# First cross attention: ScalarE copies a pair's sums out of PSUM, VectorE inverts them, GpSimd multiplies

**Profile.** How to read it: one execution, slowest core, us unless ns; L and a number is a source line. 1 busy time by engine, 2 the same in 40 slices (tenths; PEclk the granted TensorE clock), 3 DMA queues, 4 the chain that set the end, 5 groups by cost and what they waited for, 6 DMA issues and landing times. The chain is left out here.

```text
span 1326.4 us, 32802 instructions
## 1 busy us (share of the span) xinstructions
PE 993.1 (75%) x12748; PEld 810.5 (61%) x12748; DVE 749.5 (57%) x2060; ACT 576.3 (43%) x1141; POOL 620.1 (47%) x809
## 2 busy tenths in 40 slices
PE   8956887878757369999963879999999964119730
PEld 4433556666546159999962868888888853115420
DVE  3656689888677843333337744556565534752215
ACT  2334445555322047777748224554555550005310
POOL 0004365655433247777645534455565220066863
PEclk9987899999865569999985869999999986558765
DMA  9102100000001001111133200011100010002324
GB/s 389 51 1 86 49 26 25 25 25 2 2 16 48 1 21 49 47 47 48 47 73 112 105 23 7 22 41 41 41 26 19 19 34 16 0 12 38 44 28 132
DMA packets 42360, 61.01 MB, mean 46 GB/s; under 512 B 5330, under 2 KB 34517, under 8 KB 40801
## 3 DMA queue, kind: packets, MB, share of 16 engines
q1 hardware_dynamic: 31968, 45.78, 10.0%
q0 software_dynamic: 10240, 13.12, 4.7%
HBM read 44.21 MB, written 15.20 MB: 45 GB/s over the span
## 5 line engine op out<-in xcount | busy, mean ns | idle before, releaser
L989 DVE TENSOR_REDUCE x_peak<-ps 128x4 f32<-128x308 f32 x256 | 110.6, 473 | 118.4 <-PE ps L872 118.2
L697 POOL TENSOR_TENSOR x_d<-x_r,x_m 128x648 f32<-128x648 f32 x64 | 106.0, 1657 | 85.0 <-DVE x_m L560 85.0
L870 PE MATMUL ps<-x_kB,x_qT 32*128 32x256 f32 x512 | 131.3, 436 | 1.4 <-issue 0.8
L896 PE MATMUL ps<-x_qT,x_kB 32*128 32x128 f32 (+1 forms) x1280 | 125.3, 316 | 0.1
L1746 DVE TENSOR_TENSOR tile_h<-tile_g,ps 128x512 f32<-128x512 f32 x72 | 49.5, 688 | 120.5 <-PE ps L1692 120.5
L149 POOL TENSOR_SCALAR veps<-mv 128x4 f32<-128x4 f32 x64 | 16.9, 264 | 215.1 <-DVE mv L144 215.0
L1104 ACT ACTIVATE x_pT<-ps 128x512 f32<-128x512 f32 x128 | 76.3, 597 | 68.7 <-PE ps L893 68.2
L896 PEld LDWEIGHTS ps<-x_qT,x_kB 32*128 32x128 f32 (+1 forms) x1280 | 96.8, 187 | 2.5 <-issue 2.5
L648 ACT ACTIVATE x_pT<-ps 128x768 f32<-128x768 f32 x64 | 51.9, 811 | 102.0 <-PE ps L494 101.9
L1773 POOL DMA_INDIRECT moe_y<-tile_y,rt_dst x72 | 73.1, 1015 | 47.4 <-issue 30.9
L1759 POOL DMA_INDIRECT tile_x<-moe_rows,rt_src x72 | 70.5, 979 | 27.4 <-issue 21.0
(11 more groups left out here) (357 smaller groups left out, 2674.1 us busy)
## 6 DMA issues: line engine op xcount, KB each, us to landing
x_ctx<-ctx_win SPq DMA_DIRECT2D x8, 768.0 KB, 4.2
x_ctx<-ctx_rep SPq DMA_DIRECT2D x8, 720.0 KB, 4.1
moe_y<-moe_y SPq DMA_DIRECT2D x16, 256.0 KB, 3.7
expert_w<-w_T SPq DMA_DIRECT2D x3, 1024.0 KB, 11.2
x_T_sb<-x_T SPq DMA_DIRECT2D x2, 1024.0 KB, 7.8
x_tok_sb<-x_tok SPq DMA_DIRECT2D x1, 2048.0 KB, 14.1
expert_w<-gate_T SPq DMA_DIRECT2D x1, 2048.0 KB, 20.7
expert_w<-up_T SPq DMA_DIRECT2D x1, 2048.0 KB, 24.8
```

What stands on the lines that cost most here:

```text
L697: e.tensor_tensor(c_d[:, u % 2, :, :, 0:WIN], windows(u), c_m[:, u % 2, :].unsqueeze(1).unsqueeze(3).broadcast_to([P, 3, 8, WIN]), ALU.sub ...
L870: e.matmul(to[:, :, 0:64].rearrange("p j (t k) -> p j t k", t=2), q_g, first, start=True, stop=True)
L896: e.matmul(ps[0:rows_T, 2 + g, at * S:(at + 1) * S], keys_of(a_kB[:, G % 2, i, :], g, T), a_qT[32 * g:32 * g + 32, G % 2, i * S:(i + 1) * ...
L989: e.tensor_reduce(a_peak[:, b % 2, g, 4 * att:4 * att + 4], ps[:, QUERY_BANKS[u % 3], 0:4 * SK].rearrange("p (j k) -> p j k", j=4), AX.X, ...
```

**Timings so far.**

| what | value |
|---|---|
| median of three executions | 1325.78 us (1323.86 to 1329.84) |
| profiled execution, its span | 1328.18 us, 1326.4 us |
| busy over the span: TensorE, VectorE, ScalarE, GpSimd | 75%, 57%, 43%, 47% |
| busy in 250 to 280 us: TensorE, VectorE, ScalarE, GpSimd | 24.15, 24.83, 18.10, 17.93 us of 30 |
| VectorE busy in the six stretches of 30 us from 160 to 340 us | 24.83 to 27.71 us each |
| granted TensorE clock in the same stretches | 0.94 to 1.00 |
| VectorE idle before masked (L543), before add_up (L169) in the stage | 12.9 us, 11.0 us, both until TensorE |
| GpSimd's 128x512 addition (L719) | 1271 ns mean |

**Computes.**

```python
q = decoder_output @ wq_w + wq_b
k = encoder_output @ wk_w + wk_b
v = encoder_output @ wv_w + wv_b
...
score = jnp.einsum('bhqd,bhkd->bhqk', q, k) / jnp.sqrt(jnp.asarray(KEY_SIZE, dtype=jnp.float32))
score = score * mask
score = jnp.where(score == 0, jnp.float32(NEG_INF), score)
alignment = jax.nn.softmax(score, axis=-1)
context = jnp.einsum('bhqk,bhkd->bhqd', alignment, v)
context = context.transpose(0, 2, 1, 3).reshape(b, -1, H * KEY_SIZE)
heads = context @ wo_w + wo_b
```

**Modification.** The sums and numerators of a pair are copied by ScalarE from PSUM into a new SBUF tile c_sums, which frees the bank; VectorE inverts the sums from there; GpSimd multiplies the numerators by the inverse, after shifted(2b). The copy stands in ScalarE's program behind exponentials(2b-1), and the bias step contexts(m) moves behind exponentials(2b).

```diff
--- before.py
+++ after.py
@@ -404,7 +404,7 @@
 
 
 
-        X = signals("x0", "full7 free7 scored sc_free negated peak soft turned exped val_full val_free raw cT biased "
+        X = signals("x0", "full7 free7 scored sc_free negated peak soft turned exped val_full val_free raw sums_in cT biased "
                     "init zeroed shift")
         x0_scope = ExitStack()
         x0_in = [signal("x0_even_landed"), signal("x0_odd_landed")]
@@ -418,6 +418,7 @@
         c_m = sb("x0_m", [P, 2, 8], scope=x0_scope)
         c_d = sb("x0_d", [P, 2, 3, 8, 32], scope=x0_scope)
         c_pT = sb("x0_pT", [P, 2, 4, 3, S], scope=x0_scope)
+        c_sums = sb("x0_sums", [P, 2, 2, 2, S], scope=x0_scope)
         c_over = sb("x0_over", [P, 2, S], scope=x0_scope)
         c_raw = sb("x0_raw", [P, 2, 2, S], scope=x0_scope)
         c_cT = sb("x0_cT", [P, 2, GN], scope=x0_scope)
@@ -445,7 +446,7 @@
                     USE7[job_] = len(USE7)
 
 
-        X_END = (len(USE7), len(USE7), *[NU] * 7, NB, NB // 2, NB // 2, NB // 2, NG, 2, 2, 2 * NG)
+        X_END = (len(USE7), len(USE7), *[NU] * 7, NB, NB // 2, NB // 2, NB // 2, NB // 2, NG, 2, 2, 2 * NG)
 
         def x0_tensor(e):
             def job7(what, G):
@@ -501,7 +502,7 @@
                 if i == 0:
                     e.wait_ge(X.free7, USE7["V2", G] + 1)
                 if b >= 2 and b % 2 == 0:
-                    e.wait_ge(X.val_free, b // 2)
+                    e.wait_ge(X.sums_in, b // 2)
                 for summing in range(2):
                     at = (2 * (b % 2) + summing) * S
                     for T in range(3):
@@ -560,19 +561,11 @@
                 e.tensor_reduce(c_m[:, u % 2, :], c_r[:, u % 3, :].rearrange("p (h k) -> p h k", h=8), AX.X,
                                 ALU.min).then_inc(X.peak, 1)
 
-            def pair_of_sums(m):
-                return ps[:, 6, :].rearrange("p (b t q) -> p b t q", b=2, t=2)
-
             def inverse_sums(m):
-                e.wait_ge(X.val_full, 2 * m + 2)
-                e.reciprocal(c_over[:, :, :], pair_of_sums(m)[:, :, 1, :]).then_inc(X.raw, 1)
-
-            def contexts(m):
-                e.wait_ge(X.raw, m + 1)
-                if m >= 2:
-                    e.wait_ge(X.cT, m - 1)
-                e.tensor_tensor(c_raw[:, m % 2, :, :], pair_of_sums(m)[:, :, 0, :], c_over[:, :, :],
-                                ALU.mult).then_inc(X.val_free, 1)
+                e.wait_ge(X.sums_in, m + 1)
+                if m:
+                    e.wait_ge(X.val_free, m)
+                e.reciprocal(c_over[:, :, :], c_sums[:, m % 2, 1, :, :]).then_inc(X.raw, 1)
 
             def add_up(G):
                 n = USE7["out", G] + 1
@@ -599,8 +592,6 @@
                     inverse_sums(m)
                 if b < NB:
                     negative(2 * b)
-                if paired:
-                    contexts(m)
                 if b < NB:
                     masked(2 * b + 1)
                     lowest(2 * b)
@@ -648,6 +639,13 @@
                 e.activation(c_pT[:, b % 2, 2 * half:2 * half + 2, :, :].rearrange("p g t q -> p g (t q)"),
                              ps[:, 4:6, 0:3 * S], ACT.Exp, scale=-NEG).then_inc(X.exped, 1)
 
+            def sums(m):
+                e.wait_ge(X.val_full, 2 * m + 2)
+                if m >= 2:
+                    e.wait_ge(X.val_free, m - 1)
+                e.copy(c_sums[:, m % 2, :, :, :], ps[:, 6, :].rearrange("p (b t q) -> p t b q", b=2, t=2)).then_inc(
+                    X.sums_in, 1)
+
             def contexts(m):
                 G = m // 2
                 e.wait_ge(X.val_free, m + 1)
@@ -673,11 +671,13 @@
                 if 0 <= 2 * b - 1 < NU:
                     exponentials(2 * b - 1)
                 if b % 2 == 1 and 0 <= b // 2 - 1 < NB // 2:
-                    contexts(b // 2 - 1)
+                    sums(b // 2 - 1)
                 if first:
                     job7(*first)
                 if b < NB:
                     exponentials(2 * b)
+                if b % 2 == 1 and 0 <= b // 2 - 1 < NB // 2:
+                    contexts(b // 2 - 1)
                 if i == 3 and 0 <= G - 1 < NG:
                     normalized(G - 1)
                 if second:
@@ -697,6 +697,14 @@
                 e.tensor_tensor(c_d[:, u % 2, :, :, 0:WIN], windows(u),
                                 c_m[:, u % 2, :].unsqueeze(1).unsqueeze(3).broadcast_to([P, 3, 8, WIN]),
                                 ALU.subtract).then_inc(X.soft, 1)
+
+            def contexts(m):
+                e.wait_ge(X.raw, m + 1)
+                e.wait_ge(X.sums_in, m + 1)
+                if m >= 2:
+                    e.wait_ge(X.cT, m - 1)
+                e.tensor_tensor(c_raw[:, m % 2, :, :], c_sums[:, m % 2, 0, :, :], c_over[:, :, :],
+                                ALU.mult).then_inc(X.val_free, 1)
 
             def norm_shift(G):
                 at = LN_AT["x0"] + G
```

**Estimate beforehand.** VectorE was taken to bound the first cross attention; a mean stall of 4.7 us less 0.41 for the multiply and 0.2 for the negation left 4.1 us a pair, 62 us in fifteen: 1325.8 + 62 = 1388, predicted 1387, range 1369 to 1402 us.

**Outcome.** New time over old: 1.0649, so slower.

| | before | with the change |
|---|---|---|
| time, median | 1325.67 us (1323.86 to 1329.84, 4 runs) | 1413.51 us (1408.1 to 1414.4, 4 runs) |
| span of the profiled execution | 1326.4 us | 1412.6 us |
| ratio | | 1.0649, 95% interval 1.0613 to 1.0686 |
| busy: TensorE, VectorE, ScalarE, GpSimd | 993.1, 749.5, 576.3, 620.1 us | 1033.9, 741.6, 583.7, 627.7 us |

The kernel is slower by 88 us. No engine has 88 us more to do: VectorE has 8 us less, ScalarE and GpSimd have 7 to 8 us more each. TensorE has the same matmuls and is 41 us longer busy with them. So the time is waits, and a slower TensorE.

A forecast was written before the change was run, and what follows sets the result against it.

The forecast's parts named there:

- The main cause: First cross attention: VectorE's inverse must wait for the chain from the minimum through GpSimd, TensorE and ScalarE's exponential, then the copy.
- The stall: VectorE before the inverse: 4.45 us, about 4.95 us in the odd block with the key projection, mean 4.7 us.
- What comes off: On VectorE, per pair: 0.41 us for the multiply and some 0.2 us for the negation behind the inverse, leaving 4.1 us.
- the way to 1305 us: Stall hidden in existing waits, inverse 0.9 us shorter, multiply saved: 16 x 1.3 = 21 us; faster by over 0.5%: 0.03.
- The step that failed: While VectorE stands before the inverse, the others get nothing new to do; clock and TensorE waits got no size in the sum.
- a granted clock that falls: In the first cross attention, a clock lowered by a less busy TensorE would add some time; no size given.
- VectorE's 24 us of waits for TensorE: VectorE's few waits for TensorE in the first cross attention, 24 us in all, could give back a part.

**Why the prediction was wrong.**

The prediction was 1387 us with 1369 to 1402 as its range; the kernel took 1413.5 us, against 1325.7 before. It had the direction and the main mechanism, and left out a term of about 20 us. One other term came out right by luck.

**The main cause, forecast rightly.** The change puts ScalarE's copy behind the exponential of half block 2b-1, and VectorE needs the copy right after the minimum of that same half block. So VectorE waits for a round through GpSimd, TensorE and ScalarE that it has only just started. Its idle time before the inverse rose from 8.3 to 78.3 us. When the copy alone was moved half a block earlier, with every other part of the change kept, that idle time was 12.6 us and the ratio to the kernel before was 0.9998 (0.9978 to 1.0018). When, in the kernel before, VectorE alone was made to wait for the exponential, with no copy and no move of the multiply, it took 1403.1 us against 1331.2.

**The stall, its size forecast nearly rightly.** 4.45 us (by the rows it named, 4.43) and 4.95 us in turn were forecast. Eight stalls took 4.25 to 4.30 us, six took 4.77 to 4.95 us, and one near the end took 6.36 us. Fifteen pairs at 4.7 us made 70.5 us; these fifteen waited 69.8 us, 69.2 more than in the kernel before, and the last pair 8.5 us where it had waited 7.7. The eight shorter stalls and the one long one even out in this sum.

**What comes off, the size right by luck.** 0.41 us a pair for the multiply and 0.2 for the negation made 9.2 us in 15 pairs; the rows of the stage give 6.6 and 2.5. The prediction took GpSimd's multiply to be off the path. But the negation that starts beside it took 1.16 to 1.17 us where 0.79 is usual, in 14 pairs. The stage's negations took 56.7 us in the kernel before, 54.2 in the changed one, and 49.1 in the kernel that left the multiply on VectorE and only had the added wait. So about 7.6 us came off with the old overlap of negation and GpSimd, and the new multiply took some 5.1 of them back. GpSimd's multiply took 0.72 us where 0.65 was estimated, and the copy 0.58 to 0.62 where 0.58 was taken. The inverse takes 1.75 us from SBUF as from PSUM, so the way to 1305 us that the prediction named, an inverse shorter by 0.9 us, isn't there.

**The step that failed.** The prediction said that while VectorE stands it has given the others nothing new to do, that a granted clock that falls "would add some", and that VectorE's 24 us of waits for TensorE could give back a part. It put both at nothing in the sum. In fact those waits grew by 20.8 us in the stage (23.3 to 31.9 before the mask multiply, 11.0 to 23.2 before add_up; with the stage's first waits, which the 24 us leave out). TensorE now stands in 14 odd blocks too, 2.4 to 3.9 us each and 42.9 us in all until the mask multiply frees the scores' banks, where it stood 0.9 us before. The granted clock of the stage fell from 0.93 to 0.80 of full, a mixture of the two levels of 2.4 and 1.2 GHz. Right behind each of the 14 stops the 24 matmuls of the numerators took 1.51 us instead of 0.86; over the stage they did so for 17 of the 32 batches, in the kernel before for 5. TensorE's work then reached VectorE late, at the next mask multiply and at add_up. The kernel before has the same link on a small scale: behind three of its slow batches in the middle of the stage the mask multiply waited 2.5 us, and 1.6 us at the same place of the other groups there. With ten matmuls of a constant (2.3 us) put into the 14 stops of the changed kernel, the clock of the stage was 0.92, the two waits together fell from 55.1 to 35.6 us (34.3 in the kernel before) with the stall nearly unchanged (77.5 us), and the kernel took 1388.9 us, 57.7 above the kernel before on the same chip, where 61 had been forecast. So the missing term is the clock.

The Trainium skill, TensorE: Matmul & The Clock Gate, Part 1, says that half rate is the default state and that activity releases the throttle; the traces agree in that the 24 matmuls of the numerators took 1.51 us right after a stop, and 0.86 us after the fill in 13 of 14 blocks.

**The sum by what was measured:** +70.0 us stall, +8.5 and +12.2 waits for TensorE, and 7.4 us less busy time of VectorE (187.75 and 180.34 us) make 83.3; the stage took 83.4 us longer (306.9 against 223.6 us). It began 1.7 us earlier, and the later stages took 4.5 us more: 86.2 us between the spans. These last two terms aren't shown to come from the change: the stages behind this one took 957.1 us in the kernel before, and 961.0 us in the kernel with the copy half a block earlier, which was as fast.

**What to carry to other kernels.**

Before work is handed to another engine, look at what stands ahead of it in that engine's program, and at who waits for the result: a copy of 0.6 us cost 4.3 to 5 us each time, because it stood behind work that the waiting engine had just set off. When a stall of the leading engine also stops TensorE, add a term for its clock to the sum, from rows of the same matmuls at either level (here 0.86 and 1.51 us); the longer waits for TensorE were a quarter of the loss. An idle number that says only "until PE" may be the clock and not the order of work, and a few matmuls of a constant in the gap told the two apart here. And work that moves to an engine off the path can still cost the engine it left: of the 6.6 us of the multiply about 5 came back as longer negations.

**What the runs showed of the hardware.**

140 matmuls more, of no use, took the changed kernel from 1413.5 to 1388.9 us, with a granted clock of 0.92 in the stage instead of 0.80. The kernel before took 1325.7 us beside the one and 1331.2 beside the other, so by the ratios (1.0649 and 1.0429) the gain is rather more.

The inverse of 128x256 f32 on VectorE takes 1.75 us whether it reads PSUM or SBUF.

GpSimd's multiply isn't free to VectorE. In the changed kernel the negation (both inputs in SBUF) that starts while GpSimd multiplies took 1.16 us, and the one ahead of it 0.79:

```profile
282.45 0.79 DVE L554 SCALAR_TENSOR_TENSOR x_r<-x_t 128x616 f32<-128x616 f32 x1
...
284.36 0.72 POOL L706 TENSOR_TENSOR x_raw<-x_sums,x_over 128x256 f32<-128x256 f32 x1
284.57 1.16 DVE L554 SCALAR_TENSOR_TENSOR x_r<-x_t 128x616 f32<-128x616 f32 x1
```

That is 0.37 us of the 0.41 us that the multiply had cost on VectorE itself, and 14 negations of the stage show it. The negation behind the inverse gains by the change, so that all of them together took 54.2 us, against 56.7. The Trainium skill, SBUF — State Buffer, section "Who interferes with whom", says that a VectorE instruction with two SBUF inputs contends with a GpSimd instruction that reads SBUF, over a pair of ports that is an exclusive lock. These rows agree in kind, since the start of the negation within GpSimd's multiply goes with its longer time; the 0.37 us lost are less than the 0.51 us that the multiply still had to run.
